# The last attention of a four-layer kernel: float32r stacks in two row halves, 512-wide maxima, keys and values made in an earlier stage

## What was changed

Keys and values of the last attention are made in F1, eight key parts and 13 value tiles woven among that stage's matmuls, and stored to DRAM; the mask test goes to F2. Keys and queries are kept as two float32r parts, so that a head's stack has 51 rows (3 x 16 part rows, the mask row, two rows of minus the maximum), and two heads stand in the row halves, from partition 0 and from partition 64. The maxima include the mask row. They take three chunks of 512 keys and, for the last 66 keys, one reduction over four query tiles; a single matmul of the maxima is put behind each score matmul, in the other row half where it is 512 wide. The maxima's rows are written into the stack by four small DMAs a tile instead of ScalarE. The head is no stage of its own any more.

```diff
+BY_MASK = ("score", "max", "rest")
-def ffn_order(ffn, norms, norm):
+def ffn_order(ffn, norms, norm, aside):
-        parts = [(ffn.fall_steps(qb), 0.0, 1.0)]
+        parts = [(ffn.fall_steps(qb), 0.0, 1.0), (aside[qb], 0.0, 0.9)]
...
+class L3Keys:
+    def steps(self):
+        return [(self, "part", p) for p in self.parts] + [(self, "value", (kt,)) for kt in range(KT)]
...
+    def tensor(self, e, at, step, key):
+        if step == "part":
...
+            for hf in range(2):
+                m = e.matmul(PS[:, b, 0:cn], self.wk[:, hf, half * 128:half * 128 + 128], k.ctxT[:, hf, c0:c0 + cn],
+                             start=hf == 0, stop=hf == 1)
...
+        elif step == "value":
...
+            for hf in range(2):
+                e.matmul(PS[0:r, b, 0:272], k.ctxT[:, hf, kt * 128:kt * 128 + r], self.wv[:, hf, :], start=hf == 0,
+                         stop=False)
+            e.matmul(PS[0:r, b, 0:272], k.onesf[0:1, 0:r], self.bv[:], start=False, stop=True).then_inc(
+                *k.pe_proj.up(("v3", kt)))
...
+class L3Mask:
+    def steps(self):
+        return [(self, "same", (c,)) for c in range(4)] + [(self, "flag", ())]
...
 class L3Attention:
-        self.T = scope.place("T3", [128, 3, 3, 512], BF16)
+        self.T = scope.place("T3", [128, 2, 2, 512], F32R)
...
+        return [(self, "max", (u, pr, qt, c, hh)) for pr in range(2) for qt in range(4) for c in range(3)
+                for hh in (1, 0)] + [(self, "rest", (u, pr, hh)) for pr in range(2) for hh in (1, 0)]
...
     def order(self, next_load):
...
+            for kt in range(KT):
+                for i in range(4):
+                    out.append((self, "score", (u, kt, i // 2, i % 2)))
+                    if done < len(maxima):
+                        step = maxima[done]
+                        out.append(step)
...
+                if before:
+                    out.append((self, "attend", before))
...
-        elif step == "max":
+        elif step in ("max whole", "max masked"):
+            rows = slice(64 * hh, 64 * hh + 49)
...
-            e.matmul(PS[:, b, 0:kn], self.Qs[0:96, s, h, q0:q0 + 128], self.Ks[0:96, s, h, k0:k0 + kn], start=True,
-                     stop=True).then_inc(*k.pe_max.up((3, *key)))
+            m = e.matmul(PS[:, b, :], self.Qs[rows, s, pr, q0:q0 + 128], self.Ks[rows, s, pr, cs], start=True,
+                         stop=not masked)
...
+        elif step in ("rest whole", "rest masked"):
+            for qt in range(4):
+                ps = PS[:, b, 66 * qt:66 * qt + 66]
+                m = e.matmul(ps, self.Qs[rows, s, pr, q0:q0 + 128], self.Ks[rows, s, pr, ks], start=True,
+                             stop=not masked)
...
         elif step in ("score whole", "score masked"):
+            rows, ps = slice(64 * hh, 64 * hh + 51), PS[0:r, 2 * (n % 2) + hh, :]
-                m = e.matmul(ps, self.Ks[0:99, s, h, ks], self.Qs[0:99, s, h, q], start=True, stop=True)
+            m = e.matmul(ps, self.Ks[rows, s, pr, ks], self.Qs[rows, s, pr, q], start=True, stop=not masked)
...
         elif step == "max":
-            e.tensor_tensor_reduce(k.trash[:, n % 2, 0:kn], PS[:, ring.of(("max", key)), 0:kn],
-                                   self.mask.mb[:, t, k0:k0 + kn], 1.0, -3.0e38, ALU.add, ALU.max,
-                                   self.pm[:, u % 2, i:i + 1]).then_inc(*k.dv_max.up((3, *key)))
+            e.tensor_reduce(self.pm[:, u % 2, i, c:c + 1], PS[:, ring.of(("max", key)), :], AX.X, ALU.max).then_inc(
+                *k.dv_max.up((3, *key)))
...
+        elif step == "turn":
+            for h in range(4):
+                o = 64 * (h % 2) + 49
+                e.dma_start(self.Qs[o:o + 2, s, h // 2, q].bitcast(F32),
+                            self.nr[64 + 2 * h:66 + 2 * h, u % 2, :].bitcast(F32)).then_inc(
+                    *self.ld_nm[u % 2].up((u, h), 16))
...
+    keys3 = L3Keys(k, high, ffn1.ring)
+    ffn1.aside = spread(keys3.steps(), 4)
-    out.append(("A3 head", att3.head()))
```

More of the change, by code:

```diff
@@ L1946, in sync @@
-        e.dma_start(self.bk[:], a["L3_xattn_bk"]).then_inc(*self.ld.up("all", 16))
-    def tensor(self, e, at, step, key):
-        pass
-    scalar = vector = gpsimd = tensor
+        if step == "load":
+            for t, n in ((self.wk, "L3_xattn_WkT"), (self.wv, "L3_WvP")):
+                e.dma_start(t[:], a[n].rearrange("(h p) n -> p h n", p=128)).then_inc(*self.ld.up(n, 16))
+            e.dma_start(self.bk[:], a["L3_xattn_bk"]).then_inc(*self.ld.up("bk", 16))
+            e.dma_start(self.bv[:], a["L3_bvP"]).then_inc(*self.ld.up("all", 16))
+        elif step == "part":
+            half, c = key
+            j = self.parts.index(key) % 2
+            c0, cn = CHUNKS[c]
+            at.wait_ge(self.k.dv_proj, ("k3", *key))
+            e.dma_start(self.kd[:, half * 128:half * 128 + 128, c0:c0 + cn].rearrange("s p n -> p s n"),
+                        self.T[:, j, :, 0:cn].bitcast(F32)).then_inc(*self.st_k[j].up(key, 16))
+        elif step == "value":
+            kt, = key
+            r = KROWS[kt]
+            at.wait_ge(self.k.ac_proj, ("v3", kt))
+            e.dma_start(self.vd[kt * 128:kt * 128 + r, :], self.Vt[0:r, kt % 2, :]).then_inc(
+                *self.st_v[kt % 2].up(kt, 16))
@@ new lines, in tensor @@
+    def tensor(self, e, at, step, key):
+        k, PS = self.k, self.k.PS
+        if step == "part":
+            half, c = key
+            c0, cn = CHUNKS[c]
+            b = self.ring.take(at, ("k3", key))
+            at.wait_ge(self.ld, "all")
+            for hf in range(2):
+                m = e.matmul(PS[:, b, 0:cn], self.wk[:, hf, half * 128:half * 128 + 128], k.ctxT[:, hf, c0:c0 + cn],
+                             start=hf == 0, stop=hf == 1)
+            m.then_inc(*k.pe_proj.up(("k3", *key)))
+        elif step == "value":
+            kt, = key
+            r = KROWS[kt]
+            b = self.ring.take(at, ("v3", kt))
+            for hf in range(2):
[3 more added lines that the diff above has]
+                *k.pe_proj.up(("v3", kt)))
@@ new lines, in scalar @@
+    def scalar(self, e, at, step, key):
+        k, PS = self.k, self.k.PS
+        if step == "part":
+            half, c = key
+            n = self.parts.index(key)
+            cn = CHUNKS[c][1]
+            at.wait_ge(k.pe_proj, ("k3", *key))
+            at.wait_ge(self.ld, "all")
+            if n > 1:
+                at.wait_ge(self.st_k[n % 2], self.parts[n - 2])
+            e.activation(self.T[:, n % 2, 0, 0:cn], PS[:, self.ring.of(("k3", key)), 0:cn], ACT.Identity,
+                         bias=self.bk[:, half:half + 1]).then_inc(*k.ac_proj.up(("k3", *key)))
+        elif step == "value":
+            kt, = key
+            r = KROWS[kt]
+            at.wait_ge(k.pe_proj, ("v3", kt))
+            if kt > 1:
+                at.wait_ge(self.st_v[kt % 2], kt - 2)
+            e.activation(self.Vt[0:r, kt % 2, :], PS[0:r, self.ring.of(("v3", kt)), 0:272], ACT.Copy).then_inc(
+                *k.ac_proj.up(("v3", kt)))
+            self.ring.freed["v3", kt] = (k.ac_proj, ("v3", kt))
@@ new lines, in vector @@
+    def vector(self, e, at, step, key):
+        k, PS = self.k, self.k.PS
+        if step == "part":
+            half, c = key
+            n = self.parts.index(key)
+            cn = CHUNKS[c][1]
+            at.wait_ge(k.ac_proj, ("k3", *key))
+            e.scalar_tensor_tensor(out=self.T[:, n % 2, 1, 0:cn], in0=PS[:, self.ring.of(("k3", key)), 0:cn],
+                                   scalar=self.bk[:, half:half + 1], in1=self.T[:, n % 2, 0, 0:cn], op0=ALU.add,
+                                   op1=ALU.subtract).then_inc(*k.dv_proj.up(("k3", *key)))
+            self.ring.freed["k3", key] = (k.dv_proj, ("k3", *key))
@@ new lines, in gpsimd, with __init__, load_steps, sync @@
+    def gpsimd(self, e, at, step, key):
+        pass
+class L3Mask:
+    def __init__(self, k, mask, ring):
+        self.k, self.mask, self.ring = k, mask, ring
+        at = lambda name, shape, dt, off: k.nc.alloc_sbuf_tensor_at(name, shape, dt, offset=k.BIG_AT + off)
+        self.row = at("row3", [34, M], F32R, 0)
+        self.wq = at("wq3", [128, 2, D], F32, 10368)
+        self.bq = at("bq3", [128, 2], F32, 12416)
+        self.bo = at("bo3", [1, D], F32, 12448)
+        self.same = at("same3", [1, 401], F32, 13472)
+        self.flags = at("flags3", [1, 8], F32, 15104)
+        self.flag = at("flag3", [1, 1], I32, 15136)
+        self.ld = k.new("ld_q3")
+    def load_steps(self):
+        return [(self, "load", ())]
+    def steps(self):
+        return [(self, "same", (c,)) for c in range(4)] + [(self, "flag", ())]
+    def sync(self, e, at, step, key):
+        a = self.k.a
+        if step == "load":
+            e.dma_start(self.wq[:], a["L3_xattn_WqT"].rearrange("(h p) n -> p h n", p=128)).then_inc(
+                *self.ld.up("wq", 16))
+            e.dma_start(self.bq[:], a["L3_xattn_bq"]).then_inc(*self.ld.up("bq", 16))
```

(228 more changed lines are left out.)

270 lines of the change are left out of this document (101 added, 169 removed).

## The computation

```python
def _L3_xattn_ref(query, key, value, mask, Wq, bq, Wk, bk, Wv, bv, Wo, bo):
    B, S, D, H = (2, 512, 256, 16)
    DK = D // H
    Q = query @ Wq.T + bq
    K = key @ Wk.T + bk
    V = value @ Wv.T + bv
    ...            # split into H heads
    scores = jnp.einsum('bhqd,bhkd->bhqk', Q, K) / jnp.sqrt(jnp.float32(DK))
    scores = jnp.where(mask == 0, -jnp.inf, scores)
    weights = jax.nn.softmax(scores, axis=-1)
    attn = jnp.einsum('bhqk,bhkd->bhqd', weights, V)
    attn = attn.transpose(0, 2, 1, 3).reshape(b, -1, D)
    return attn @ Wo.T + bo
...
x = x + _L3_xattn_ref(_layernorm(x), ctx, ctx, mask, ...)
x = x + _L3_ffn_ref(_layernorm(x), ...)
```

## Baseline

| quantity | before |
|---|---|
| median of 3 runs | 2951.6 us (2940.38 to 2952.14) |
| the profiled execution's own time | 2969.89 us |
| its span in the profile | 2968.1 us |
| mean granted TensorE clock | 0.912 |
| busy: TensorE / VectorE / ScalarE | 88% / 62% / 42% |
| A3 head, A3 main part, F3 (in the span) | 1901 to 2067.5, to 2822, to 2968 us |

### Profiler output for the unedited kernel

How to read it: one execution, slowest core, us unless ns; L and a number is a source line. 1 busy time by engine, 2 the same in 40 slices (tenths; PEclk the granted TensorE clock), 3 DMA queues, 4 the chain that set the end, 5 groups by cost and what they waited for, 6 DMA issues and landing times.

```text
span 2968.1 us, 35462 instructions
## 1 busy us (share of the span) xinstructions
PE 2603.2 (88%) x12672; PEld 1254.3 (42%) x12672; DVE 1854.0 (62%) x4857; ACT 1254.8 (42%) x1668; POOL 510.0 (17%) x285
## 2 busy tenths in 40 slices
PE   8999999988587849999889997758999999999978
PEld 3322222223222217786647785523333333333267
DVE  5676777876487673244522536634867787787476
ACT  2333334444164402224311325423655666666753
POOL 0333333433032245000045200000000000000011
PEclk8999999999598879998768998866999999999989
DMA  3000000000200032000032000161003003000032
GB/s 111 1 1 1 1 1 1 1 1 1 98 27 1 1 118 89 1 1 1 1 107 88 23 1 8 35 86 38 1 1 39 1 1 39 1 29 1 1 137 91
DMA packets 44252, 87.80 MB, mean 30 GB/s; under 512 B 5669, under 2 KB 31785, under 8 KB 43049
## 3 DMA queue, kind: packets, MB, share of 16 engines
q1 hardware_dynamic: 44074, 85.52, 10.5%
HBM read 77.74 MB, written 7.77 MB: 29 GB/s over the span
## 4 chain that ended last, share of the span: by engine, by line
PE 55%; DVE 10%; issue 5%; ACT 4%; DMA 2%; SPq 0%; POOL 0%; DVEq 0%; ACTq 0%; POOLq 0%
PE PS L2183 8%; PE PS L1296 6%; PE PS L2138 6%; PE PS L2164 5%; PE PS L913 4%; PE PS L1254 2%; PE PS L1277 2%; PE PS L1278 2%; PE PS L1279 2%; PE PS L895 1%; PE PS L2206 1%; DVE xg L323 1%; PE PS L1080 1%; PE PS L1071 1%; PE PS L372 1%
## 5 line engine op out<-in xcount | busy, mean ns | idle before, releaser
L2326 DVE CUSTOM_DVE_ANT_0 trash<-PS,mb 128x400 bf16<-128x400 f32 (+1 forms) x1024 | 529.4, 573 | 188.6 <-PE PS L2138 187.0
L2267 ACT ACTIVATE P<-PS 128x1024 f32<-128x1024 f32 (+1 forms) x416 | 410.3, 1022 | 246.4 <-PE PS L2164 242.6
L2138 PE MATMUL PS<-Ks,Qs 96*128 96x400 bf16 (+1 forms) x1024 | 341.4, 347 | 47.3 <-DMA Ks<-k_parts 32.7
L681 ACT ACTIVATE P<-PS 128x1024 f32<-128x1024 f32 (+1 forms) x208 | 212.7, 1024 | 317.7 <-PE PS L596 294.8
L2164 PE MATMUL PS<-Qs,Ks 99*128 99x512 bf16 (+1 forms) x832 | 309.5, 387 | 11.9 <-ACT Qs L2253 11.6
L713 DVE TENSOR_REDUCE pm<-PS 128x1 f32<-128x400 f32 (+1 forms) x512 | 264.9, 562 | 75.5 <-PE PS L562 72.8
L2183 PE MATMUL PS<-P,V 128*17 128x512 f32 (+1 forms) x1664 | 257.9, 608 | 2.0 <-ACT P L2267 2.0
L2138 PEld LDWEIGHTS PS<-Ks,Qs 96*128 96x128 bf16 x1024 | 96.6, 98 | 343.1 <-DVE pm L2326 234.5
L609 PE MATMUL PS<-P,V 128*64 128x512 f32 (+1 forms) x832 | 227.5, 625 | 4.9 <-ACT P L681 4.9
L519 POOL TENSOR_TENSOR odd<-odd,P 128x1024 f32<-128x1024 f32 x64 | 164.7, 2573 | 255.8 <-ACT P L681 255.8
L1147 POOL TENSOR_SCALAR mb<-mi 128x1601 bf16<-128x1601 int32 x28 | 157.3, 5618 | 96.6 <-DMA mi<-in_mask 95.7
(11 more groups left out here) (347 smaller groups left out, 4845.2 us busy)
## 6 DMA issues: line engine op xcount, KB each, us to landing
mi<-in_mask SPq DMA_DIRECT2D x32, 800.5 KB, 4.3
We<-in_L_ffn_w SPq DMA_DIRECT2D x16, 1024.0 KB, 7.3
Wg<-gate_rows SPq DMA_DIRECT2D x8, 1024.0 KB, 11.1
Qs<-q_parts SPq DMA_DIRECT2D x24, 256.0 KB, 15.5
Ks<-k_parts SPq DMA_DIRECT2D x24, 200.1 KB, 16.7
q_parts<-T SPq DMA_DIRECT2D x8, 384.0 KB, 2.5
X<-in_x SPq DMA_DIRECT2D x4, 512.0 KB, 8.5
ex<-in_L_ffn_experts SPq DMA_DIRECT2D x8, 256.0 KB, 5.5
```

The source lines that it names most:

```text
L681: e.activation(self.P[0:r, n % 4, :, :], PS[0:r, b:b + 2, :], ACT.Exp, scale=0.125).then_inc(*k.ac_exp.up(("A", n)))
L2138: e.matmul(PS[:, b, 0:kn], self.Qs[0:96, s, h, q0:q0 + 128], self.Ks[0:96, s, h, k0:k0 + kn], start=True, stop=True).then_inc(*k.pe_max.up ...
L2267: e.activation(self.P[0:r, n % 4, :, :], PS[0:r, b:b + 2, :], ACT.Exp, scale=0.25).then_inc(*k.ac_exp.up((3, n)))
L2326: e.tensor_tensor_reduce(k.trash[:, n % 2, 0:kn], PS[:, ring.of(("max", key)), 0:kn], self.mask.mb[:, t, k0:k0 + kn], 1.0, -3.0e38, ALU.ad ...
```

## Forecast, written ahead of the run

The prediction took VectorE to become the limit of the last attention's tiles, with waits for three banks. From 2951.6 us it took 115 (head), added 42 (moved work) and took 104 (tiles): 2775 us, between 2710 and 2870 us.

## On the chip

The kernel now needs 3.9% less time.

The kernel takes 2832.7 us (median of 4 runs, 2821.8 to 2845.2) where the kernel before takes 2951.9 us (also 4 runs): a ratio of 0.961, with a 95% interval from 0.956 to 0.965. The forecast was 2775 us, in a range from 2710 to 2870 us.

What follows compares the result with a forecast made beforehand.

Steps and rivals of the forecast that it cites:

- The moved work: Feed-forward stages ahead: 13 value tiles at about 2.9 us of TensorE, key parts and mask sums add an estimated 42 us.
- The steady tile: Last attention: VectorE becomes the limit, near 36 us plus waits for its three banks, 39.5 us a tile.
- A pair was to start every 0.23 us: Last attention's tiles: float32r pairs in the row halves, 100 matmuls in 12 us, where scores and maxima took about 22.
- All tiles: Last attention: 6.5 us less in each of 16 tiles, 104 us less.
- The head: Before the last attention's first tile: of 166.5 us an estimated 50 us stay, so 115 us go.
- each 512-wide reduction would wait out its matmul: Tiles, strongest way to end slower: waits of some 0.3 us, 52 us a tile, 2975 us in all; slower 0.05.
- tiles without the overlap stay near 46 us: Last attention's tiles: if only the halves fail to overlap, about 2880 us in all; no chance of its own given.

## Review

### Why the prediction was right in direction and 58 us too low

**The main cause.** The change saves 162 us in the last attention, about half in each of two places, and pays 39 us back. Its head went from 168.0 to 88.2 us, because keys, values and the mask test are no longer made there. Its 16 tiles went from 751.8 to 669.2 us, a steady one from 46.0 to 39.7 us, because a score and a maximum now run side by side in the two row halves, with single maxima placed so that each has a score beside it. The tile's part is shown by a run: with all stacks read in one half a steady tile takes 44.0 instead of 39.7 us at full clock, with TensorE busy for all of it (the kernel took 3125 us, because the clock fell as well). A second run agrees but changes more than one thing: with 64 maxima of 400 columns instead of 48 of 512 and four small ones, where half of the scores are also followed by a maximum in their own row half, the tile takes about 44 us, and the kernel 2924 us. What the remaining 2 us of the steady tile come from was not tried. The head's part was read from traces alone; moving the work back was not tried.

**The moved work: right, in part by luck.** The prediction held that 42 us of it come back in the feed-forward stages. They grew by 28.2 and 11.2 us, 39.4 together. But the granted clock of the first of them rose from 0.83 to 0.93 with the added work, and that of the second fell from 0.85 to 0.82; neither was in the forecast.

**The steady tile: right in size, and in the main in its reason.** Forecast were 39.5 us, measured are 39.7. The forecast took VectorE as the limit, with near 36 us of work and the rest in waits for three banks. VectorE was busy for 34.1 us and idle for 5.6, so a term that was too large and one that was too small nearly cancel. What binds is a round through both engines. In a round without small steps VectorE makes four reductions, 2.48 us in one go, and then idles for about 0.2 us until the next round's first maximum, which stands behind the value matmuls; TensorE in turn makes the round's fourth maximum only when the first one's reduction, 0.70 us, has set its bank free: 2.70 us a round. The Trainium skill, TensorEngine Tiling (Array Packing), section PSUM Bottleneck, says that packing speeds up TensorE but not the emptying of PSUM, which can become the bottleneck; this case's trace agrees, with 4.3 us of the tile coming back when the reductions read half of their columns. TensorE was not as far behind as the forecast had it. A pair was to start every 0.23 us, 50 pairs in 12 us; with the reductions halved, where TensorE alone sets the pace, a pair takes 0.36 us, about 18 us for 50, and the tile 35.4 us.

**All tiles: 104 us forecast, 82.6 measured.** The step multiplied the steady tile's 6.5 us by 16. But tiles at the beginning and at the end are longer than a steady one. Above 16 steady tiles, the tiles took 15.8 us before the change and 34.0 after it, and the mean granted clock of the main part fell from 0.99 to 0.95. One tile of the first four took 53.3 us at a clock of 0.72, and two near the end, where the last normalization runs beside them, 47.2 and 45.0 us at 0.89. A second trace of almost the same kernel, with only a load delayed in the head, has 53.2, 47.2 and 44.0 us in the same tiles, so that is no accident of one execution. What lowers the clock there is open.

**The head: 115 us forecast, 79.8 measured.** This is the term that was sized worst. It was to shrink to 50 us, for one query projection, its trip through DRAM and a set of maxima, and shrank to 88.2. Two things were left out. The trip is longer: the first maximum ran 31 us after the head's begin. Of these, the first query part's store took 11.7 us to land where the others have a median of 2.8, and then 14 small loads were issued one after another on ScalarE's queue, 9.2 us for 13 of them and 3.9 us more until the last had landed. And three more query projections stand among the maxima, 15.5 us with the copies of their results, in which no maximum's matmul runs. The granted clock, 0.53 in the head with TensorE busy for 52.5 of 88.2 us, counts there: these projections took 3.5 to 3.7 us, and those in later tiles 1.9 to 2.0 us. In the stretches of maxima VectorE is full anyway (6.80 of 6.80 us in one of them). Delaying the values' load did not help (89.7 us).

**The rivals.** That each 512-wide reduction would wait out its matmul and make the tiles 52 us did not happen: reductions make up 7.4 us of a steady tile's chain, and VectorE does four of them back to back. That tiles without the overlap stay near 46 us, at 2880 us in all, was close for the tile (44.0 us at full clock) and far off for the total (3125 us), because the clock fell as well.

### What to carry to other kernels

When two small matmuls share the array in its row halves, place them as neighbours all the way, one partner for each: maxima that outnumbered their scores, and fell into the scores' own half every other time, gave most of the gain back here. After that, look at the chain and at what each engine would need alone, and not at one busy share: a steady tile took 39.7 us with TensorE, which alone needs 35.4 us, and VectorE, busy for 34.1 us, passing three banks between them. Multiply a steady tile only after looking at the first and the last ones. Count work that is moved to another stage at its full price there, and a new start of a stage with the clock, the queues and the issues that it will meet.

### What was not expected of the hardware

The granted clock fell to half without any gap in TensorE's work. With all stacks in one row half the records show this (windows of 5 us, across one fall):

```profile
2615.00:2620.00 5.00, 5.00 (x26) 3.05 (x27) 3.86 (x7) 2.67 (x3) 0.00 (x0) 1.00 0.25 69
2620.00:2625.00 5.00, 5.00 (x29) 2.15 (x28) 4.29 (x8) 3.29 (x5) 0.00 (x0) 1.00 0.00 2
2625.00:2630.00 5.00, 5.00 (x16) 2.23 (x16) 2.82 (x5) 2.62 (x3) 0.00 (x0) 0.52 0.00 0
```

TensorE was busy for all 5.00 us of each window and went from 2.4 to 1.2 GHz; the scores and maxima, over 49 to 51 rows, ran one at a time there, with the value matmuls between them. With pairs in both halves the same instructions kept 0.95 of the clock over the main part, and 0.98 with the reductions over half of their columns, where TensorE was busy for all of a steady tile (35.40 of 35.40 us). With pairs broken up by 64 maxima for 52 scores it was 0.89, and with the stacks of 96 to 99 rows before the change 0.99. The Trainium skill, TensorE: Matmul & The Clock Gate, Part 1, tells of a throttle that activity releases and idle time brings back; idle time is not what came before this fall, so here the measurement decides. What it is in these kernels that sets the clock, no run isolates.
